# Values products of an attention kernel, ordered by key chunk over eight heads instead of by head pair

**Trace summary.** The page is one execution under the profiler, slowest core; times in us unless marked ns, Lnnn a source line. Parts: engine busy times, 40 slices in busy tenths (PEclk is TensorE's granted clock), DMA queues, the critical chain, the costliest instruction groups (busy, mean ns, idle before and its releaser), DMA issues. The chain is left out here.

```text
span 4617.9 us, 90251 instructions
## 1 busy us (share of the span) xinstructions
PE 3832.6 (83%) x22026; PEld 2720.1 (59%) x22026; DVE 3846.5 (83%) x22176; ACT 2192.0 (47%) x7588; POOL 2581.5 (56%) x4937
## 2 busy tenths in 40 slices
PE   5888888888888888888888888888888679889688
PEld 3555565555655555556555555655565458656477
DVE  4999999999999999999999999999999332556522
ACT  2555555555555555555555555555555233322133
POOL 2767766776776666767766676667667320111210
PEclk8888778878887778878888787777878589777599
DMA  2111111111111111111111111111111100000000
GB/s 81 31 27 27 26 26 26 27 30 30 26 31 24 28 26 26 26 26 26 32 26 28 26 26 26 26 26 26 26 26 28 40 1 1 1 1 1 1 1 19
DMA packets 176316, 110.29 MB, mean 24 GB/s; under 512 B 74418, under 2 KB 172852, under 8 KB 175796
## 3 DMA queue, kind: packets, MB, share of 16 engines
q1 hardware_dynamic: 175796, 104.51, 11.5%
HBM read 16.39 MB, written 2.10 MB: 4 GB/s over the span
## 5 line engine op out<-in xcount | busy, mean ns | idle before, releaser
L739 DVE MATCH_REPLACE8 left<-top,left 128x112 f32<-128x112 f32 (+17 forms) x5408 | 1409.0, 266 | 0.0
L753 DVE MAX8 top<-left 128x8 f32<-128x112 f32 (+18 forms) x5600 | 1368.4, 283 | 3.4
L669 ACT COPY pT<-bank 128x128 f32<-128x128 f32 (+11 forms) x1536 | 346.7, 265 | 947.7 <-PE bank L597 939.7
L597 PE MATMUL bank<-spost,e 128*128 128x128 f32 (+15 forms) x2816 | 593.7, 348 | 126.0 <-POOL spost L859 125.9
L590 PE MATMUL bank<-gathered,pre 128*128 128x40 f32 (+31 forms) x2048 | 535.4, 386 | 81.5 <-DMA gathered<-dots 51.5
L857 POOL TENSOR_TENSOR rtotal<-total,minus_one 128x2 f32<-128x2 f32 x512 | 384.7, 751 | 384.4 <-ACT e_early L660 189.5
L597 PEld LDWEIGHTS bank<-spost,e 128*128 128x128 f32 (+15 forms) x2816 | 396.8, 197 | 322.3 <-POOL spost L859 165.0
L842 POOL TENSOR_SCALAR below<-mixed,top 128x136 f32<-128x136 f32 (+8 forms) x576 | 566.2, 995 | 0.0
L590 PEld LDWEIGHTS bank<-gathered,pre 128*128 128x128 f32 x2048 | 376.1, 225 | 190.6 <-issue 94.3
L859 POOL TENSOR_SCALAR spost<-post,rtotal 128x128 f32<-128x128 f32 x1024 | 392.6, 394 | 124.1 <-PE bank L597 77.8
L739 DVE MATCH_VALUE_LOAD left<-top,left 128x8 f32 x5408 | 401.0, 74 | 5.0
(11 more groups left out here) (208 smaller groups left out, 7305.9 us busy)
## 6 DMA issues: line engine op xcount, KB each, us to landing
gathered<-dots SPq DMA_DIRECT2D x32, 144.0 KB
gathered<-dots SPq DMA_DIRECT2D x32, 140.0 KB
gathered<-dots SPq DMA_DIRECT2D x32, 136.0 KB
gathered<-dots SPq DMA_DIRECT2D x32, 132.0 KB
v<-in_mem_v SPq DMA_DIRECT2D x32, 128.0 KB, 2.3
gathered<-dots SPq DMA_DIRECT2D x32, 128.0 KB
ew<-in_ew SPq DMA_DIRECT2D x16, 256.0 KB, 5.5
gathered<-dots SPq DMA_DIRECT2D x32, 124.0 KB
```

The costliest lines, as they stand in the source:

```text
L597: last = nc.tensor.matmul(post_bank[n % 2][base(k):base(k) + m, k * P:(k + 1) * P], powers(n)[:, j:j + m], spost[:, n % 2, :], start=True, ...
L669: last = act.copy(pT[half][k][rows, :, at:at + ROWS], post_bank[n % 2][rows, k * P:(k + 1) * P].rearrange("p (h i) -> p h i", i=ROWS))
L739: at[n] = link(dve.match_replace(to, top[:, n % TOPS, r - 8:r], remaining(n, r - 8), TAKEN))
L753: found = dve.max(top[:, n % TOPS, r:r + 8], remaining(n, r))
```

**Old kernel.**

| what | us |
|---|---|
| median of 3 runs (lowest, highest) | 4603.15 (4594.7, 4610.32) |
| profiled execution, its time and its span | 4619.63, 4617.9 |
| TensorE busy | 3832.6 (83%) |
| VectorE busy | 3846.5 (83%) |
| VectorE busy in 600 to 1100 us | 494.87 of 500 |
| mean granted TensorE clock | 0.798 of full speed |
| values products, full-height instructions, x3136 | 378.3 |
| values products, short instructions, x2080 | 296.3 |

**Task.**

```
dots = einsum('bhij,hk->bkij', (q @ k^T) * SCALE, pre)      # 16 heads, 256 queries, 32 + 256 keys
dots = where(causal, -max, dots); dots = where(dots < 64th largest, -max, dots)
attn = einsum('bhij,hk->bkij', softmax(dots), post)
out  = einsum('bhij,bhjd->bhid', attn, v)                   # <- this one
x    = x + out @ wo + bo;  x = x + gelu(layer_norm(x) @ w1 + b1) @ w2 + b2
```

**Change tried.** A call for an odd `n` now does the products of both calls, eight heads, and the call for an even `n` only acquires the bank. The loop over the key chunks is outside, the loop over the four head pairs inside. The start flag is set at the first chunk of the first pair only.

```diff
+                if n % 2 == 0:
+                    return
                 parts = key_chunks(WI[half])
-                for pair in range(2 * n, 2 * n + 2):
-                    c = pair % 4
-                    for k, (j, m) in enumerate(parts):
+                for k, (j, m) in enumerate(parts):
+                    for pair in range(2 * n - 2, 2 * n + 2):
+                        c = pair % 4
                         for lo in (0, DH):
                             h = 2 * pair + lo // DH
                             last = nc.tensor.matmul(side_bank[b][lo:lo + DH, c * P:(c + 1) * P],
                                                     v[base(k):base(k) + m, k, h * DH:(h + 1) * DH],
                                                     pT[half][k][base(k):base(k) + m, h, :],
-                                                    start=(k == 0), stop=(k == len(parts) - 1))
-                if n % 2 == 1:
-                    last.then_inc(s_full[b], 1)
+                                                    start=(k == 0 and c == 0), stop=(k == len(parts) - 1),
+                                                    skip_group_check=True)
+                last.then_inc(s_full[b], 1)
```

**Predicted.** The prediction took VectorE to bound most of the attention part; ten projection waits at 2.3 us each gave up to 23 us, of which 20 were taken from 4603 us, giving 4583 us, range 4562 to 4602 us.

**Outcome.** Run time went down by 1.1%.

The changed kernel takes 4536.4 us (median of six runs, 4524.3 to 4559.3) against 4590.9 us for the kernel before in the same six rounds (4569.2 to 4610.3). The ratio is 0.9885, with a 95% interval of 0.9848 to 0.9923: 1.15% faster, some 54 us. In six rounds the kernel before came to 4590.9 us, 12 us lower, so the kernel gained 54 us where 20 were expected, more than twice as much.

A forecast was written before the change was run, and what follows sets the result against it.

The forecast's parts named there:

- 20 were expected: Attention part: of up to 23 us coming off VectorE's chain at the ten projection waits, the prediction took 20.
- VectorE bounds the attention part, and only its waits for the output projection can be gained.: Attention part: VectorE busy 494.9 of 500 us in one stretch; it waits for the projection ten times, 73.4 us.
- A group of products pays a fixed 0.13 us at full clock (0.19 at half clock) when the height of the tile changes.: Values products: fixed part read as the price of changing tile height; second-half blocks pay it eight times before, twice after.
- The rival: Values products: column-block moves cost the fixed part, twelve times instead of eight; about 4619 us; slower by over 0.3%: 0.07.
- At half clock the change saves 1.1 us per block, so 2.3 us per wait and 23 us in all.: Second half's two blocks ahead of each projection: six fixed parts of 0.19 us saved per block, over ten waits.
- The granted clock may fall in other places than before.: TensorE's clock: may fall elsewhere, which moves which steps wait; no size and no separate chance given.
- What TensorE saves elsewhere ends as idle time.: TensorE's queue: the rest of the saving, some 100 us over 32 steps, becomes idle time of TensorE.

**Why the time fell by more than twice the forecast.**

The main cause of the outcome is TensorE's clock, not the time that the blocks take at full clock. A block is the products of eight heads; the two blocks of the second half stand ahead of the output projection that VectorE waits for. When they began at half clock in the kernel before, the clock came back only 8.8 to 8.9 us behind their start, in six steps, or not before their end, in two and in the very first. The two blocks then took 12.0 to 14.65 us, against 8.14 us at full clock, and these are the nine steps in which VectorE waited 4.1 to 7.6 us for the projection. In the new order the products come in stretches of 32 and 16 instructions of one height. In the three steps ahead of the last that began at half clock, the clock was back 1.9 to 2.8 us behind the start, the two blocks took 7.9 us at most, and all nine waits are gone. The number that shows it: with the time saved at full clock put back by useless dense products ahead of each block (8.11 us, as before) the kernel took 4533.0 us, as fast as the change itself, and 43 us less than a kernel with the second half in the old order, without these products, which also spans 8.14 us at full clock (4575.8 us). That fewer steps began at half clock (two and not eight, by one trace of each) is not the reason: with the new order in the second half alone five of them did, besides the first and the last, the clock was back after 2.0 to 2.3 us, VectorE waited for the projection in none of them, and the kernel took 4536.2 us.

The steps of the forecast, one by one:

- *VectorE bounds the attention part, and only its waits for the output projection can be gained.* Mostly right. Of the 79 us between the two traces 64 are waits of VectorE for TensorE; but 21.5 us are busy time of VectorE, which the forecast left out.
- *A group of products pays a fixed 0.13 us at full clock (0.19 at half clock) when the height of the tile changes.* Right, and shown: with the old order kept and all tiles of the second half at 128 rows, a pair of heads took 0.66 us and not 0.95, and the kernel 4515.5 us. The new order saved 0.89 us per block at full clock, against 0.8 forecast. The rival, that moving to another column block costs it, is refuted by that run, which moves as often as before.
- *At half clock the change saves 1.1 us per block, so 2.3 us per wait and 23 us in all.* This is the step that failed. It took the pace at half clock and left the clock where it was. The two blocks together did not get 2.3 us shorter in the waiting steps, but 4.6 to 4.8 us (12.0 or 12.1 to 7.4 us) and in the longest 7.1 us (14.5 to 7.4 us), because in the new order the clock also comes back sooner. So each wait went altogether, 46.1 us for the nine, and not 2.3 us of each. The last wait, at the end of the attention part, fell by 5.7 us (27.3 to 21.6): its two blocks took 9.8 and not 13.5 us, of which 2.3 us are the forecast gain of pace and the rest goes with the clock, which rose ahead of their end.
- *The granted clock may fall in other places than before.* It was mentioned without a size and without a link to the change. It is the mechanism. In the record of the clock, the half-clock stretches that slowed a pair of blocks, between the first step and the last, lasted 17.1 us (six) or 37.6 us (two) before, and 10.2 us after, and in all ten the clock had fallen 8.0 to 8.4 us ahead of the blocks.
- *What TensorE saves elsewhere ends as idle time.* Right within the error for the first half, whose blocks stand ahead of none of these waits: with the first half alone in the new order the ratio was 0.9974 (0.9945 to 1.0003), with the second alone 0.9875 (0.983 to 0.9921).

Why the old order keeps the half clock longer is told by the rows only so far: TensorE's records show it busy for 5.00 of 5.00 us in such a stretch of the old order, at a granted clock of 0.50, and for 2.00 of 2.00 us in the new order, just ahead of the rise. What differs is the work per us, 39 instructions in the 5.00 us against 21 in the 2.00, since the old order loses 0.19 us at each change of height. 32 dense products ahead of the old order brought the clock back 2.1 to 2.3 us behind their start in all six steps between the first and the last that began at half clock, and the old order then kept it. The Trainium skill, TensorE: Matmul & The Clock Gate, Part 1, states the direction: "the default state is throttled, and activity releases the throttle". The runs agree with that direction. That a stop inside a record that looks busy counts as missing activity is my reading, and was not measured by itself. Nor is the new order always enough: in the last step of the changed kernel the half clock lasted 8.3 us behind the start of the blocks, and many blocks of the first half (16 and 16 instructions) ran at half clock for all of their 3.9 us.

A longer queue does count too, beyond a limit. The same 32 products ahead of the old order cost about as much as they gained (4614.3 against 4607.6 us for the kernel before in the same rounds), since at 9.89 us for filler and blocks VectorE began to wait up to 2.8 us in many more places; behind the blocks, where they help no clock ahead of the projection, they cost 38 us (4645.6 us). So VectorE's slack lies between 8.1 and 9.9 us of these blocks, an estimate from these traces: at 8.14 us and less no step of the kernels without filler shows a wait for the projection, apart from the last.

Open is the busy time of VectorE, 21.5 of the 79 us between the two traces: 3420.5 us before and 3399.0 after for the same instructions. Part of it is one operation that reads two tiles, 58.1 us before and 51.6 after for 64 of them, most of which take about 1.0 us (54 before, 40 after) and the others 0.48 to 0.9 us. GpSimd is at work beside all of the long ones, but beside four of the six shortest ones before too, so that contention with it is not shown. The busy time was 3394 to 3432 us over the eight traces, and no run isolated what sets it. Nor is it explained why the kernel with equal heights is 21 us faster than the new order (4515.5 and 4536.4 us), with 0.4 us less in each pair of blocks; VectorE's wait for the exponentials was 4.1 us there against 27.4.

**What to carry to other kernels.**

Put matmuls of one tile height together, or pad the odd chunk with zero rows to the height of the others where the buffers allow it: here the padding was the better of the two, 4515.5 against 4536.4 us. Cost such a change at both clocks, and then ask whether it changes the clock: long blocks at half clock were where another engine waited, and there the two blocks got 4.6 to 7.1 us shorter, where the pace at half clock alone was worth 2.3 us. A stretch in which TensorE looks fully busy can still be held at half clock; compare starts, not busy time.

**What the runs showed of the hardware that was not expected.**

- A change between tiles of 128x64 and 32x64 costs 0.13 us at full clock and 0.19 us at half clock. With tiles of equal height, moving among column blocks and accumulating in one region cost nothing that the trace shows (0.055 us per instruction throughout).
- Useless products can be free: 32 per step ahead of the changed kernel's blocks left it at 4533.0 us (4536.4 without them), with 8.11 us for products and filler at full clock. Ahead of the old order they brought the clock back, but at 9.89 us they gained nothing (4614.3 against 4607.6 us).
- The record of the granted clock and the pace agree closely. In the kernel before, the matmul instructions that take 0.42 us each at 1389.5 us stand in a stretch that the record has at half clock, from 1381.7 us on, and behind 1624.05 us, where it has the rise, groups of eight take 0.59 us from start to start and not 1.05.
- One kernel spreads over 41 us from run to run, on one core. The number of steps whose blocks fall on half clock differs from trace to trace (eight before, four and five in the two other kernels that kept the old order in the second half and had nothing ahead of it), and in the kernel before and in the one with the first half alone each was worth 3.6 to 7.6 us of VectorE's waiting.
